# Moving a group of layer norms behind an attention's scaling, reordering two tiles' masks, and fusing one norm with its residual

### What is the reference?

```python
# x: (2, 2048, 256)
x = x + LN(attention(LN(x)))          # 16 heads of 16, full sequence, gamma and beta on its own norm
x = x + LN(ffn(LN(x)))                # ffn: two layers of local attention and gated feed-forward

def attention(x):
    h = x + positional_encoding
    out = softmax(q @ k.T / 4) @ v @ Wo + bo
    y = h + out
    return (y - mean(y)) * rsqrt(var(y) + 1e-5) * gamma + beta        # first norm

def layer(x):                         # 8 heads of 64, window 128
    h = shift_token(x)                # half of the columns come from the token before
    q, k, v = split(h @ wqkv)
    q, k = rotary(l2norm(q) * qs, l2norm(k) * ks)
    x = x + softmax(mask(8 * q @ k.T)) @ v @ wo
    h = LN(shift_token(x)) * lg + lb
    a, g = split(h @ w1 + b1)
    return x + (a * gelu(g)) @ w2 + b2
```

### Which lines change?

Four things change. The second norm of a group becomes one instruction per tile, y times rstd plus x, without the mean taken off; so x1 is off by a level of mean times rstd in each row. The third norm takes its own mean off and is not touched by that. POOL takes the level off x1 in the second pass, between the rotary tables and the deviations, and the last norm waits for it. For this the means and deviations are kept per norm. Third, on VectorE tile 1's masks come before tile 2's sum of squares and before its norm, and TensorE makes tile 1's scores in full before it turns tile 2's queries. Fourth, group 2's norms leave the stretch between the masks and go behind tile 2's scaling, its moments between the two additions of the heads and its third norm behind them.

```diff
--- before.py
+++ after.py
@@ -1143,8 +1143,9 @@
         assert D == 2 * P and Q_TILES <= FC and CH * Q_TILES <= 2 * HEADS and OWN % 2 == 0
         y = [act_t[:, g * MIX_TILES:(g + 1) * MIX_TILES, :] for g in range(MIXES)]
         turned_attn = probs_t[0][:, 0:CH * Q_TILES, :].rearrange("p (c j) t -> p c (j t)", c=CH)
-        m_stats, m_mv = per_mix("m_stats", [P, MIX_TILES, 6]), per_mix("m_mv", [P, MIX_TILES, 2])
-        m_var, m_rstd = per_mix("m_var", [P, MIX_TILES]), per_mix("m_rstd", [P, MIX_TILES])
+        m_stats, m_mv = per_mix("m_stats", [P, MIX_TILES, 6]), per_mix("m_mv", [P, NORMS, MIX_TILES, 2])
+        m_var, m_rstd = per_mix("m_var", [P, MIX_TILES]), per_mix("m_rstd", [P, NORMS, MIX_TILES])
+        m_level = per_mix("m_level", [P, MIX_TILES])
         e_stats, e_mv = sb("e_stats", [P, Q_TILES, 6]), sb("e_mv", [P, Q_TILES, 2])
         e_var, e_rstd = sb("e_var", [P, Q_TILES]), sb("e_rstd", [P, Q_TILES])
 
@@ -1267,6 +1268,7 @@
         mix_var_ready = [sem(f"mix_var_ready{g}") for g in range(MIXES)]
         mix_rstd_ready = [sem(f"mix_rstd_ready{g}") for g in range(MIXES)]
         entered = [sem(f"entered{g}") for g in range(MIXES)]
+        level_ready, levelled = sem("level_ready"), sem("levelled")
         end_step, end_var_ready, end_rstd_ready = sem("end_step"), sem("end_var_ready"), sem("end_rstd_ready")
         end_centred, out_ready = sem("end_centred"), sem("out_ready")
         rot_ready = signals("rot_ready", tasks=every)
@@ -1380,8 +1382,18 @@
 
             def mix_deviation(g, n):
                 pool.wait_ge(mix_var_ready[g], n + 1)
-                nc.gpsimd.tensor_tensor(m_rstd[g][:], m_var[g][:], neg_half[:, 0:MIX_TILES],
+                nc.gpsimd.tensor_tensor(m_rstd[g][:, n], m_var[g][:], neg_half[:, 0:MIX_TILES],
                                         ALU.pow).then_inc(mix_rstd_ready[g], 1)
+
+            def level_out(g):
+
+                pool.wait_ge(entered[g], MIX_TILES)
+                nc.gpsimd.tensor_tensor(m_level[g][:], m_mv[g][:, 1, :, 0], m_rstd[g][:, 1], ALU.mult).then_inc(level_ready, 1)
+                pool.wait_ge(level_ready, g + 1)
+                for j, w in enumerate(mix_tiles(g)):
+                    x1 = attn[:, tile_slot(w)]
+                    nc.gpsimd.tensor_tensor(x1, x1, m_level[g][:, j:j + 1].broadcast_to([P, D]),
+                                            ALU.subtract).then_inc(levelled, 1)
 
             def end_deviation(t):
                 w = TASKS[t][1]
@@ -1410,6 +1422,9 @@
                 tasks = pair_tasks(p)
                 for t in tasks:
                     angles(t)
+                if p == 2:
+                    for g in range(MIXES):
+                        level_out(g)
                 for t in feed_tasks(p):
                     deviation(t)
                 for t in tasks:
@@ -1629,10 +1644,10 @@
             make_qkv(2)
             turn_qk(1)
             make_scores(1, 0)
+            make_scores(1, 1)
             turn_qk(2)
-            make_scores(2, 0)
-            for t in pair_tasks(0):
-                make_scores(t, 1)
+            for part in range(2):
+                make_scores(2, part)
             weigh_pair(pair_tasks(0), [], 0)
             for p in range(1, PASSES):
                 tasks, feed = pair_tasks(p), feed_tasks(p)
@@ -1970,52 +1985,46 @@
                 mix_did(g, nc.vector.tensor_tensor(y[g], mixed_bank[g][:].rearrange("p (j d) -> p j d", d=D),
                                                    hidden[:, g * MIX_TILES:(g + 1) * MIX_TILES, :], ALU.add))
 
-            def mix_moments(g, src):
+            def mix_moments(g, n, src):
                 mix_settled(g)
                 for j in range(MIX_TILES):
                     mix_did(g, nc.vector.bn_stats(m_stats[g][:, j], src[j]))
                 mix_settled(g)
                 for j in range(MIX_TILES):
-                    mix_did(g, nc.vector.bn_aggr(m_mv[g][:, j], m_stats[g][:, j]))
+                    mix_did(g, nc.vector.bn_aggr(m_mv[g][:, n, j], m_stats[g][:, j]))
                 mix_settled(g)
-                nc.vector.tensor_scalar(m_var[g][:], m_mv[g][:, :, 1], EPS, None, ALU.add).then_inc(mix_var_ready[g], 1)
+                nc.vector.tensor_scalar(m_var[g][:], m_mv[g][:, n, :, 1], EPS, None, ALU.add).then_inc(mix_var_ready[g], 1)
 
             def y_of(g):
                 return [y[g][:, j] for j in range(MIX_TILES)]
 
             def x1_of(g):
                 return [attn[:, tile_slot(w)] for w in mix_tiles(g)]
-
-            def centred(g, n, to, src):
-
-                dve.wait_ge(mix_rstd_ready[g], n + 1)
-                for j in range(MIX_TILES):
-                    yield j, nc.vector.tensor_scalar(to[j], src[j], m_mv[g][:, j, 0:1], m_rstd[g][:, j:j + 1],
-                                                     ALU.subtract, ALU.mult)
 
             def first_norm(g):
                 dve.wait_ge(rows_loaded, 16 * 2)
                 dve.wait_ge(mix_rstd_ready[g], 1)
                 for j in range(MIX_TILES):
-                    mix_did(g, nc.vector.scalar_tensor_tensor(y[g][:, j], y[g][:, j], m_mv[g][:, j, 0:1], rows[:, 0],
+                    mix_did(g, nc.vector.scalar_tensor_tensor(y[g][:, j], y[g][:, j], m_mv[g][:, 0, j, 0:1], rows[:, 0],
                                                               ALU.subtract, ALU.mult))
                 mix_settled(g)
                 for j in range(MIX_TILES):
-                    mix_did(g, nc.vector.scalar_tensor_tensor(y[g][:, j], y[g][:, j], m_rstd[g][:, j:j + 1], rows[:, 1],
+                    mix_did(g, nc.vector.scalar_tensor_tensor(y[g][:, j], y[g][:, j], m_rstd[g][:, 0, j:j + 1], rows[:, 1],
                                                               ALU.mult, ALU.add))
 
             def second_norm(g):
-                for j, ins in centred(g, 1, y_of(g), y_of(g)):
-                    mix_did(g, ins)
-                mix_settled(g)
+
+                dve.wait_ge(mix_rstd_ready[g], 2)
                 dve.wait_ge(x_loaded, 16)
-
                 for j, w in enumerate(mix_tiles(g)):
-                    mix_did(g, nc.vector.tensor_tensor(attn[:, tile_slot(w)], y[g][:, j], x_in[:, w], ALU.add))
+                    mix_did(g, nc.vector.scalar_tensor_tensor(attn[:, tile_slot(w)], y[g][:, j], m_rstd[g][:, 1, j:j + 1],
+                                                              x_in[:, w], ALU.mult, ALU.add))
 
             def third_norm(g):
-                for j, ins in centred(g, 2, [hidden[:, w] for w in mix_tiles(g)], x1_of(g)):
-                    ins.then_inc(entered[g], 1)
+                dve.wait_ge(mix_rstd_ready[g], 3)
+                for j, w in enumerate(mix_tiles(g)):
+                    nc.vector.tensor_scalar(hidden[:, w], attn[:, tile_slot(w)], m_mv[g][:, 2, j, 0:1],
+                                            m_rstd[g][:, 2, j:j + 1], ALU.subtract, ALU.mult).then_inc(entered[g], 1)
 
             def end_moments(t):
                 n, (b, w) = last_layer.index(t), (t % 2, TASKS[t][1])
@@ -2033,6 +2042,8 @@
                 nc.vector.tensor_scalar(hidden[:, w], hidden[:, w], e_mv[:, w, 0:1], e_rstd[:, w:w + 1],
                                         ALU.subtract, ALU.mult).then_inc(end_centred, 1)
                 dve.wait_ge(end_centred, n + 1)
+                if n == 0:
+                    dve.wait_ge(levelled, Q_TILES)
                 nc.vector.tensor_tensor(hidden[:, w], hidden[:, w], attn[:, tile_slot(w)], ALU.add).then_inc(out_ready, 1)
 
             def weigh_pair(tasks, feed, p):
@@ -2052,20 +2063,20 @@
 
 
             add_h(0)
-            mix_moments(0, y_of(0))
+            mix_moments(0, 0, y_of(0))
             add_h(1)
             first_norm(0)
-            mix_moments(0, y_of(0))
-            mix_moments(1, y_of(1))
+            mix_moments(0, 1, y_of(0))
+            mix_moments(1, 0, y_of(1))
             second_norm(0)
-            mix_moments(0, x1_of(0))
+            mix_moments(0, 2, x1_of(0))
             add_h(2)
             third_norm(0)
             first_norm(1)
-            mix_moments(1, y_of(1))
-            mix_moments(2, y_of(2))
+            mix_moments(1, 1, y_of(1))
+            mix_moments(2, 0, y_of(2))
             second_norm(1)
-            mix_moments(1, x1_of(1))
+            mix_moments(1, 2, x1_of(1))
             weights_ready(dve)
             dve.wait_ge(consts, N_CONST)
 
@@ -2078,22 +2089,27 @@
             turn_halves(1)
             rotate(1)
             over_norm(1)
+            mask_scores(1, 0)
             sum_squares(2)
             turn_halves(2)
             rotate(2)
-            over_norm(2)
-            mask_scores(1, 0)
-            first_norm(2)
-            mix_moments(2, y_of(2))
-            mask_scores(2, 0)
             mask_scores(1, 1)
             shift_scores(1)
-            second_norm(2)
-            mix_moments(2, x1_of(2))
+            over_norm(2)
+            mask_scores(2, 0)
             mask_scores(2, 1)
             shift_scores(2)
```

(11 more changed lines are left out.)

### Where does the old version spend its time?

The page is one execution under the profiler, slowest core; times in us unless marked ns, Lnnn a source line. Parts: engine busy times, 40 slices in busy tenths (PEclk is TensorE's granted clock), DMA queues, the critical chain, the costliest instruction groups (busy, mean ns, idle before and its releaser), DMA issues. The chain is left out here.

```text
span 635.5 us, 16043 instructions; the slowest of 8 cores (624.9 to 635.5 us)
## 1 busy us (share of the span) xinstructions
PE 566.2 (89%) x6590; PEld 357.6 (56%) x6590; DVE 460.2 (72%) x910; ACT 387.2 (61%) x857; POOL 185.8 (29%) x252
## 2 busy tenths in 40 slices
PE   1989797999999999999996665999999999999885
PEld 1535344566654565656535234766766767756674
DVE  4658697799998999999703999477477477567725
ACT  2662366788887888888892246266565556655630
POOL 3685022333223333210000440270180180081101
PEclk9999899899999999999997696899999999999989
DMA  6697257223334433320006000000000000000000
GB/s 169 193 137 166 44 56 91 62 78 92 94 73 73 89 86 88 90 57 3 3 2 162 3 2 0 1 2 0 2 1 1 1 1 2 1 0 2 1 10 34
DMA packets 25993, 31.31 MB, mean 49 GB/s; under 512 B 7268, under 2 KB 22468, under 8 KB 25920
## 3 DMA queue, kind: packets, MB, share of 16 engines
q1 hardware_dynamic: 20848, 21.28, 14.6%
q0 software_dynamic: 4352, 8.93, 7.9%
q10 hardware_dynamic: 720, 0.07, 0.1%
HBM read 24.76 MB, written 4.92 MB: 47 GB/s over the span
## 5 line engine op out<-in xcount | busy, mean ns | idle before, releaser
L624 DVE TENSOR_REDUCE max_part<-ps_ring 128x2 f32<-128x1024 f32 x192 | 227.5, 1221 | 26.8 <-PE ps_ring L846 25.9
L761 ACT ACTIVATE x_in<-ps_s 128x487 f32<-128x487 f32 (+1 forms) x192 | 98.8, 579 | 34.5 <-PE ps_s L897 34.1
L761 ACT ACTIVATE pe_in<-ps_s 128x487 f32<-128x487 f32 (+1 forms) x192 | 101.8, 579 | 18.8 <-PE ps_s L897 14.7
L897 PE MATMUL ps_s<-part 98*32 98x487 bf16 (+3 forms) x1024 | 74.5, 323 | 5.7 <-issue 3.0
L897 PE MATMUL ps_s<-q_stack,k_stack 98*32 98x243 bf16 (+3 forms) x1024 | 75.6, 320 | 2.6 <-issue 1.4
L846 PE MATMUL ps_ring<-part 96*32 96x512 bf16 (+1 forms) x736 | 70.7, 382 | 0.3
L846 PE MATMUL ps_ring<-k_stack,q_stack 96*32 96x512 bf16 (+1 forms) x736 | 68.1, 380 | 2.9 <-DMA k_stack<-k_scratch 1.9
L913 PE MATMUL ps_o<-x_in,v_pad 128*32 128x365 f32 x512 | 60.8, 471 | 0.0
L1736 ACT ACTIVATE lscores<-lscores,s_bias,s_scale 128x256 f32<-128x256 f32 x80 | 46.8, 586 | 19.0 <-DVE s_bias L1925 19.0
L913 PE MATMUL ps_o<-pe_in,v_pad 128*32 128x365 f32 x512 | 57.7, 475 | 0.4 <-ACT pe_in L761 0.4
L897 PEld LDWEIGHTS ps_s<-part 98*32 98x32 bf16 x1024 | 35.9, 96 | 35.1 <-issue 9.7
(11 more groups left out here) (216 smaller groups left out, 1050.3 us busy)
## 6 DMA issues: line engine op xcount, KB each, us to landing
k_scratch<-part SPq DMA_DIRECT2D x12, 256.0 KB, 6.7
wqkv_sb<-in_L_ffn_wqkv POOLq DMA_DIRECT2D x24, 128.0 KB, 2.7
w_sb<-in_L_ffn_w POOLq DMA_DIRECT2D x16, 170.5 KB, 2.6
part<-k_scratch SPq DMA_DIRECT2D x8, 192.0 KB, 3.6
k_stack<-k_scratch SPq DMA_DIRECT2D x7, 192.0 KB, 3.8
w_sb<-in_L_ffn_w POOLq DMA_DIRECT2D x10, 128.0 KB, 2.4
pe_in<-in_const_pe SPq DMA_DIRECT2D x2, 512.0 KB, 11.2
wqkv_sb<-in_x SPq DMA_DIRECT2D x2, 512.0 KB, 9.0
```

The source lines that it names most:

```text
L624: nc.vector.reduce_max(to, use_bank(i)[0:rows, :, :], AX_X).then_inc(ring_left, 1)
L761: nc.scalar.activation(probs[at % P_BUFS][:, lo:hi], s_bank(i)[:, 0:hi - lo], ACT.Exp, scale=DH1 ** -0.5).then_inc(s_left, 1)
L897: mm = nc.tensor.matmul(s_bank(i)[at, to:to + b - a], k_stack[u][0:STACK, k + at.start:k + at.stop], q_stack[u][0:STACK, a:b], start=True, ...
```

### How long did it take before?

| what | value |
|---|---|
| time, median of 3 runs | 635.14 us (634.43 to 635.85) |
| profiled execution, slowest core (core 0) | 635.5 us |
| cores | 624.9 to 635.5 us |
| TensorE (PE) busy | 566.2 us, 89% |
| VectorE (DVE) busy | 460.2 us, 72% |
| ScalarE (ACT) busy | 387.2 us, 61% |
| GpSimd (POOL) busy | 185.8 us, 29% |
| 384 to 392 us: PE, DVE, ACT busy | 3.56, 7.77, 4.78 of 8 us; clock 0.71 |
| 392 to 400 us: PE, DVE, ACT busy | 6.18, 6.91, 4.68 of 8 us; clock 0.50 |
| 420 to 440 us: PE, DVE, POOL busy | 19.05, 14.05, 7.45 of 20 us; clock 1.00 |
| second norm of a group: centring (L1993), adding x (L2014) | 0.73 and 0.76 us for two tiles |
| a SCALAR_TENSOR_TENSOR of that size (L2000) | 0.88 us for two tiles |
| moments of a group (L1976, L1979, L1981) | 0.75, 0.25 and 0.17 us |
| the power on POOL (L1383) | 0.70 us |

### What was expected?

VectorE was taken as the bound from 374 to 401 us, TensorE from about 410 us. Costs of 2.5 + 0.9 + 2.7 us summed to 6.1 us slower; predicted 640.9 us, range 637.8 to 643.2.

### What happened to the run time?

Slower: a run takes 1.1% more time than it did.

The changed kernel takes 642.3 us (median of six runs, 638.67 to 643.81) beside 635.5 us for the kernel before in the same rounds. The ratio is 1.0109 (95% interval 1.0070 to 1.0148), so the change costs some 6.9 us. Some runs had the cores of one die at a lower clock than the others; they and such cores are left out of what follows, and where that left too few runs for a ratio, the stages of the undisturbed cores are compared.

What follows compares the result with a forecast made beforehand.

Steps and rivals of the forecast that it cites:

- the stretch of the masks: Tile 1's and 2's masks and scores: scaling starts 2.3 to 2.7 us later; 2.5 us enters the sum.
- POOL's levelling: Second pass: levelling six tiles, about 5.1 us, delays deviations to 466 us; TensorE stalls 2.7 us for normed rows.
- VectorE would idle where the norms had stood: Between the masks: removing about 6.3 us of norms leaves VectorE mostly idle, some 3.7 us before tile 1's first scores end.
- The size of it: Mask stretch: tile 2's bias at 394.6 us instead of 391.3, and the scaling 2.3 to 2.7 us later.
- ScalarE could not start earlier: Tile 1's exponentials: no earlier start, since ScalarE copies tile 2's keys before them; no separate size given.
- The third norm behind the heads: After the heads are mixed: tile 4's input waits for moments, POOL's power and the third norm, 0.9 us more.
- The strongest case for a faster kernel: Masks overlap exponentials, levelling hides, VectorE's 6.3 us less before the scaling gives some 632 us; chance of faster 0.07.

### Why was the prediction right, and what it missed?

The forecast was 640.9 us, from three costs: 2.5 us in the stretch of the masks, 0.9 us behind the addition of the heads, 2.7 us for POOL's levelling. They add up to 6.1 us, which on the 635.1 us of the kernel before is 641.2 and not 640.9. The kernel takes 642.3 us, at a ratio of 1.0109 (1.0070 to 1.0148) to before.

The main cause of the slowdown is the new order of the two tiles' scores and masks. With the old order put back alone, on TensorE and VectorE together, the kernel took 0.9986 (0.9939 to 1.0032) of the time before. The stages below are those of the second stage, cut at instructions that every variant has; the addition of the heads adds an attention's result to a tile, and there are ten of them. The stage up to the fifth fell from 170.6 to 163.7 us with the old order, against 161.9 us before the change. The second cause is the place of POOL's levelling. With the levelling alone moved behind the powers that give the roots of the same pass, the ratio was 1.0060 (1.0019 to 1.0101) and that stage took 166.1 us.

**That VectorE would idle where the norms had stood: right.** Forecast was a wait of some 3.7 us for tile 1's first scores, then nothing to cover two rounds of scores and masks of tile 2. The waits in the changed kernel are 4.09, 4.86 and 2.18 us. The biases of the exponentials, which end the masks of tile 1 and of tile 2, are 10.85 us apart instead of 4.28. With the norms put back into these gaps the biases stayed 10.84 us apart, so the 6.3 us of norms that the change took off VectorE there were off the critical path under the new order.

**The size of it: too small.** Forecast was tile 2's bias 3.3 us later, and measured from the start of the stage it came 4.3 us later (52.0 against 47.8 us). The largest piece of the difference lies between the end of tile 2's norm and its first scores: the forecast took 2.0 us (1.9 before), and it was 2.7 us. TensorE's transposes ran at half clock behind a wait of 6.23 us, 1.12 us for four instead of 0.66 behind a wait of 2.65. VectorE's first wait was 0.4 us longer than forecast. The two rounds of scores and masks took 7.3 us where some 7.1 were forecast; their scores ran at the lower clock in the kernel before too, so the clock there is no miss of the forecast. The heads were added 3.2 us later where 2.5 were forecast.

**That ScalarE could not start earlier: right.** Tile 1's bias was ready at 379.71 us and its exponentials began at 383.20, behind the copies of tile 2's queries and keys. Counted from the start of the stage, the bias came 2.3 us earlier than before and the exponentials 0.9 us later.

**The third norm behind the heads: right in kind, 0.9 us forecast, 1.4 us measured.** The norm itself was taken at 0.73 us for two tiles and ran 1.54 us, with POOL's two additions of the bias row at the same time. With the norms put back between the masks this part fell to 6.23 us from 7.67, as before the change.

**POOL's levelling: 2.7 us forecast, 2.7 us measured, by two misses that cancel.** The levelling took 4.3 us and not 5.1, as one subtraction took 0.59 us and not the 0.72 of the bias additions. But one of VectorE's four centring instructions behind it took 1.22 us instead of 0.34, beside POOL, which had begun to turn halves of the queries by then. What the forecast did not have is the clock: after the stall, some 2.6 us with four short transposes in it, the granted clock was 0.59 in the next four microseconds and the part behind it took 9.86 us, on six of eight cores. The other two cores had the same stall, kept the full clock and took 8.17 us, so the clock costs 1.7 us. Against the 8.52 us of the kernel before that is 1.3 us more, since 0.35 us of the stall are made good behind it.

**What hid in the total.** The forecast sum was 6.1 us. Up to the fifth addition of the heads the change cost 8.7 us, and the traced execution took 1.6 us less behind that, between the ninth and the tenth, where the clock did not fall as it had before. No step of the forecast has that gain. The unchanged kernel, traced once more, took 130.3 us on one core and 128.6 us on another for the part behind the fifth addition, so the full clock does not need the change. Whether the change makes it likelier stays open: the long form was on 11 of 16 cores in the two traces of the kernel before, and on five of 48 in those of the changed kernel and its variants. That the total came out at 7 us and not near 9 is luck as far as the forecast goes.

**Whether the moved norms help at all.** With the old order, moving the norms shortened the way to the first added heads from 62.8 to 61.5 us, and the norms' own chain behind the heads cost 1.4 us. Four kernels, all with the fused norm and the early levelling, give the whole of it, in us up to the fifth addition: old order and old place of the norms 162.5, old order and moved norms 163.7, new order and old place 168.3, both new 170.6. So the order costs 5.8 or 6.9 us, of which 1.7 and 0.8 us lie in the second pass, where more cores of the kernels with the new order had the half clock behind the levelling; up to the first added heads it costs 4.3 or 6.5 us. Moving the norms gains nothing in either order. Of its 2.3 us in the new order 1.4 are the chain behind the heads; the rest lies within the spread of the cores. The strongest case for a faster kernel, that 6.3 us less on VectorE would reach the end, fails on this.

What set the clock in the two places where cores differ was not settled. The Trainium skill says in "TensorE: Matmul & The Clock Gate", section "Part 1: The HAM clock gate", that the monitor of TensorE's activity runs free of the kernel, so that the point of a change varies; the two outcomes for one sequence of instructions agree with that (8.17 or 9.86 us behind the levelling's stall), and no run here tested it.

### What carries over to other kernels?

When work is taken off a saturated engine, find what that engine would wait for in its place before counting the gain: two tiles that take turns on two engines hide each other's round trips, and an order that finishes one tile first lays them bare. Put side work of an idle engine behind the last thing that others wait for in that stage, not ahead of it: the same levelling cost 2.7 us in one place, 4 us where the clock fell behind it, and nothing a few instructions later, where the parts of the second pass took 6.72 and 8.53 us, as without it. Compare variants by stages cut at common instructions when the first stage scatters more than the effect.

### What did the runs show of the hardware?

VectorE's centring stretches when POOL works on SBUF beside it. Centring 128x128 from SBUF took 0.34 us alone and 1.22 us when it began 0.12 us behind one of POOL's turnings of 1.25 us, and it ended 0.1 us behind that one. The next centring took its input from PSUM and ran its usual 0.40 us, beside the second turning. The third norm took 0.73 us for two tiles, and 1.54 us beside POOL's additions. The Trainium skill has this in "SBUF — State Buffer", section "SBUF: two separate sides": VectorE and GpSimd share a port pair under an exclusive lock that is held for the whole instruction; on VectorE's side it concerns instructions in a two-port mode and those with two inputs in SBUF. This trace agrees, with 1.22 us for 0.34; which mode the centring had no run shows.

It goes the other way as well, here in the variant with the levelling late. POOL's two subtractions of 128x256 took 1.19 us ahead of the deviations. Behind the roots the first pair, which ran beside VectorE's rotation and norm products, took 2.69 us: 1.60 us for the one that began 0.10 us behind a rotation product of 1.22 us, and 1.12 us for the other. The two pairs behind them took 1.18 us each. It cost nothing there.

A stall of TensorE of some 2.6 us, broken by four short transposes, was followed by half clock (0.59 of full over four microseconds) on six cores and by full clock on two, and the six took 1.7 us longer behind it (9.86 against 8.17 us). In the last pass one sequence of instructions, between the ninth and the tenth addition of the heads, took 12.3 us where the clock fell and 10.6 us where it did not.
